# Denominators' PSUM bank from a ring of three, and the four engines' steps in another order

### What does this kernel compute?

```python
def ffn(x):                       # M = 64, INNER = 16
    s = einsum('btd,dm->btm', x, Win) + bin_
    h = relu(s[..., None] * W1 + b1)
    g = einsum('btmh,mh->btm', h, W2) + b2
    return einsum('btm,md->btd', g, Wout) + bout

def attn(x):                      # 16 heads of 32
    q, k, v = split(x @ w_attn, 3)
    q, k = elu(q) + 1, elu(k) + 1
    # causal: S += k v^T, z += k at each token
    num, den = q . S, sum(q * z)
    return (num / (den + 1e-6)) @ w_proj

x = x + 0.5 * ffn(layernorm(x))
x = x + attn(layernorm(x))
x = x + 0.5 * ffn(layernorm(x))
```

### What does the change do?

`("den", j, 0)` is given a bank out of `RING` alone instead of out of all seven, and `("xT", j + 1, 0)` comes one place later in the ring's order. On TensorE `channels(j + 1, 0)` moves behind `scores(j, 1)`. ScalarE, VectorE and GpSimd do the same steps in another order: on ScalarE the copies `key` and `values` come ahead of `normalise(L2, j + 1, 0)` and those of later tiles shift; on VectorE the `transposed(1, j + 2, ...)` steps are spread among the projections, two `hidden` steps come ahead of the first `mask`, and `hidden(j, 5)` ahead of `update(j, 0)`; on GpSimd the `bias` steps go between the `mask` steps. Nothing is added or left out. Below, the later part of VectorE's list is cut.

```diff
@@ -218,14 +218,15 @@
             give(ATT + RING, ("o1", b, 0), ("o1", b, 1), ("o1", b, 2), ("o1", b, 3))
         give(ATT + RING, ("xT", 0, 0), ("xT", 0, 1), ("xT", 0, 2), ("xT", 0, 3))
         for j in range(NB + 2):
-            give(ATT + RING, ("k", j, 0), ("k", j, 1), ("q", j, 0), ("q", j, 1), ("k", j, 2), ("k", j, 3), ("q", j, 2), ("q", j, 3), ("v", j, 0), ("key", j, 0), ("den", j, 0))
+            give(ATT + RING, ("k", j, 0), ("k", j, 1), ("q", j, 0), ("q", j, 1), ("k", j, 2), ("k", j, 3), ("q", j, 2), ("q", j, 3), ("v", j, 0), ("key", j, 0))
+            give(RING, ("den", j, 0))
             if on(j - 1) or on(j + 2):
                 give_all("in", j, 0)
             give(ATT + RING, ("v", j, 1))
             give_all("sc", j, 0)
-            give(RING, ("v", j, 2), ("up", j, 0), ("key", j, 1), ("v", j, 3), ("xT", j + 1, 0))
+            give(RING, ("v", j, 2), ("up", j, 0), ("key", j, 1), ("v", j, 3))
             give_all("sc", j, 1)
-            give(RING, ("y", j, 0), ("up", j, 1), ("key", j, 2))
+            give(RING, ("xT", j + 1, 0), ("y", j, 0), ("up", j, 1), ("key", j, 2))
             give_all("sc", j, 2)
             give(RING, ("y", j, 1), ("up", j, 2), ("xT", j + 1, 1))
             give_all("sc", j, 3)
@@ -392,37 +393,41 @@
             for j in range(NB + 2):
                 if on(j):
                     zsum(j, 0)
-                if on(j - 1):
-                    bias(0, j - 1, 0)
-                if on(j):
                     zsum(j, 1)
                     zsum(j, 2)
                     zsum(j, 3)
-                if on(j + 2):
-                    bias(1, j + 2, 0)
-                    bias(1, j + 2, 1)
-                    bias(1, j + 2, 2)
+                if on(j - 1):
+                    bias(0, j - 1, 0)
                 if on(j):
                     mask(j, 0, 0)
                     mask(j, 0, 2)
+                if on(j + 2):
+                    bias(1, j + 2, 0)
+                if on(j):
+                    mask(j, 1, 0)
+                    mask(j, 1, 2)
+                if on(j + 2):
+                    bias(1, j + 2, 1)
+                if on(j):
+                    mask(j, 2, 0)
+                    mask(j, 2, 2)
+                if on(j + 2):
+                    bias(1, j + 2, 2)
                 if on(j - 1):
                     bias(0, j - 1, 1)
-                if on(j):
-                    mask(j, 1, 0)
-                    mask(j, 1, 2)
-                    mask(j, 2, 0)
-                    mask(j, 2, 2)
-                if on(j - 1):
                     bias(0, j - 1, 2)
-                    bias(0, j - 1, 3)
                 if on(j):
                     mask(j, 3, 0)
                     mask(j, 3, 2)
+                if on(j - 1):
+                    bias(0, j - 1, 3)
+                if on(j + 2):
+                    bias(1, j + 2, 3)
+                if on(j):
                     rstds(L3, j)
                 if on(j + 3):
                     rstds(L1, j + 3)
                 if on(j + 2):
-                    bias(1, j + 2, 3)
                     rstds(L2, j + 2)
 
 
@@ -562,28 +567,29 @@
             for j in range(NB + 2):
                 if on(j):
                     project(j, 1, 0)
+                if on(j + 2):
+                    normalise(L1, j + 2, 0)
+                if on(j):
                     project(j, 1, 1)
                     project(j, 0, 0)
+                if on(j + 2):
+                    normalise(L1, j + 2, 1)
+                if on(j):
                     project(j, 0, 1)
                 if on(j + 2):
-                    normalise(L1, j + 2, 0)
+                    normalise(L1, j + 2, 2)
                 if on(j):
                     project(j, 1, 2)
+                if on(j + 2):
+                    normalise(L1, j + 2, 3)
+                if on(j):
                     project(j, 1, 3)
-                if on(j + 2):
-                    normalise(L1, j + 2, 1)
-                    normalise(L1, j + 2, 2)
-                if on(j):
                     project(j, 0, 2)
-                if on(j + 2):
-                    normalise(L1, j + 2, 3)
-                if on(j):
                     project(j, 0, 3)
-                if on(j + 1):
-                    normalise(L2, j + 1, 0)
-                if on(j):
                     key(j, 0)
                     values(j, 0)
+                if on(j + 1):
+                    normalise(L2, j + 1, 0)
                 if on(j - 1) or on(j + 2):
                     ff_bias(j)
                     hidden(j, 0)
@@ -606,45 +612,45 @@
                     hidden(j, 7)
                 if on(j):
                     ysplit(j, 0)
+                    key(j, 1)
                 if on(j - 1) or on(j + 2):
                     hidden(j, 8)
-                if on(j):
-                    key(j, 1)
+                    hidden(j, 9)
+                if on(j):
                     score(j, 1, 0)
                     score(j, 1, 2)
                 if on(j - 1) or on(j + 2):
-                    hidden(j, 9)
                     hidden(j, 10)
+                if on(j + 1):
+                    channels(j + 1, 0)
                 if on(j):
                     values(j, 3)
-                if on(j + 1):
-                    channels(j + 1, 0)
-                if on(j):
                     ysplit(j, 1)
                 if on(j - 1) or on(j + 2):
                     hidden(j, 11)
+                if on(j + 1):
+                    normalise(L2, j + 1, 1)
                 if on(j):
                     score(j, 2, 0)
                     score(j, 2, 2)
+                if on(j - 1) or on(j + 2):
+                    hidden(j, 12)
+                if on(j):
                     key(j, 2)
                 if on(j - 1) or on(j + 2):
-                    hidden(j, 12)
                     hidden(j, 13)
-                if on(j + 1):
-                    normalise(L2, j + 1, 1)
                 if on(j):
                     ysplit(j, 2)
-                if on(j - 1) or on(j + 2):
-                    hidden(j, 14)
                 if on(j + 1):
                     normalise(L2, j + 1, 2)
+                    channels(j + 1, 1)
                 if on(j):
                     score(j, 3, 0)
                     score(j, 3, 2)
                 if on(j + 1):
-                    channels(j + 1, 1)
                     normalise(L2, j + 1, 3)
                 if on(j - 1) or on(j + 2):
+                    hidden(j, 14)
                     hidden(j, 15)
                 if on(j):
                     ysplit(j, 3)
@@ -843,36 +849,39 @@
                     project(j, 1, 0)
                     project(j, 0, 0)
                     zsum(j, 0)
+                if on(j + 2):
+                    transposed(1, j + 2, 0)
+                if on(j):
                     project(j, 0, 1)
+                if on(j + 2):
+                    transposed(1, j + 2, 1)
                 if on(j) and carries(j):
                     carry(j, 0)
                 if on(j):
                     project(j, 1, 1)
+                if on(j + 2):
+                    transposed(1, j + 2, 2)
+                if on(j):
+                    project(j, 1, 2)
                     zsum(j, 1)
-                    project(j, 1, 2)
+                    project(j, 1, 3)
                 if on(j) and carries(j):
                     carry(j, 1)
-                if on(j + 2):
-                    transposed(1, j + 2, 0)
-                    transposed(1, j + 2, 1)
-                if on(j):
-                    project(j, 1, 3)
+                if on(j):
                     zsum(j, 2)
                 if on(j) and carries(j):
                     carry(j, 2)
                 if on(j):
+                    project(j, 0, 2)
+                if on(j + 2):
+                    transposed(1, j + 2, 3)
+                if on(j):
                     zsum(j, 3)
-                    project(j, 0, 2)
+                    project(j, 0, 3)
                 if on(j) and carries(j):
                     carry(j, 3)
-                if on(j + 2):
-                    transposed(1, j + 2, 2)
-                if on(j):
-                    project(j, 0, 3)
                 if on(j + 3):
                     stats(L1, j + 3, 0)
-                if on(j + 2):
-                    transposed(1, j + 2, 3)
                 if on(j):
                     rec(j)
                 if on(j + 3):
@@ -880,19 +889,19 @@
                     stats(L1, j + 3, 2)
                 if on(j - 1) or on(j + 2):
                     hidden(j, 0)
+                    hidden(j, 1)
                 if on(j):
                     mask(j, 0, 1)
+                if on(j - 1) or on(j + 2):
+                    hidden(j, 2)
+                if on(j):
                     mask(j, 0, 3)
                 if on(j - 1) or on(j + 2):
-                    hidden(j, 1)
-                    hidden(j, 2)
                     hidden(j, 3)
                     hidden(j, 4)
```

(64 more changed lines are left out.)

### Where does the old version spend its time?

The page is one execution under the profiler, slowest core; times in us unless marked ns, Lnnn a source line. Parts: engine busy times, 40 slices in busy tenths (PEclk is TensorE's granted clock), DMA queues, the critical chain, the costliest instruction groups (busy, mean ns, idle before and its releaser), DMA issues.

```text
span 2358.3 us, 74773 instructions
## 1 busy us (share of the span) xinstructions
PE 2272.6 (96%) x32578; PEld 1767.1 (75%) x32578; DVE 1932.4 (82%) x3346; ACT 1425.8 (60%) x2267; POOL 810.8 (34%) x864
## 2 busy tenths in 40 slices
PE   3999999999999999999999999999999999999995
PEld 2777777777777777777777777777777777777774
DVE  6679888888888889888889888879888889887766
ACT  5556657556556556657566657556657566657554
POOL 5233233333233333233333233333233333233222
PEclk7999999999999999999999999999999999999997
DMA  5001101111111111112111101111111111101111
GB/s 175 20 20 38 53 24 57 56 56 37 40 37 56 56 56 38 51 25 56 56 56 38 56 21 56 55 56 37 53 23 56 56 56 38 56 21 39 38 38 37
DMA packets 49656, 111.52 MB, mean 47 GB/s; under 512 B 8241, under 2 KB 10289, under 8 KB 45234
## 3 DMA queue, kind: packets, MB, share of 16 engines
q1 hardware_dynamic: 49330, 106.74, 15.3%
HBM read 72.12 MB, written 34.60 MB: 45 GB/s over the span
## 4 chain that ended last, share of the span: by engine, by line
PE 94%; DVE 2%; issue 1%; SPq 1%; ACT 0%; DMA 0%; POOL 0%; DVEq 0%; ACTq 0%; POOLq 0%
PE bank L1011 39%; PE att L1011 24%; PE att L1127 6%; PE att L1152 6%; PE att L1040 6%; PE att L1069 3%; PE bank L1078 2%; PE att L1143 2%; PE bank L1115 2%; PE bank L1163 1%; PE bank L1069 1%; DVE acc_psum L717 1%; PE att L1095 1%; PE bank L1095 1%; DMA qT<-in_L_attn_w_attn_dram 0%
## 5 line engine op out<-in xcount | busy, mean ns | idle before, releaser
L458 ACT ACTIVATE xhat<-res,nmr,rstd 128x512 f32<-128x512 f32 x384 | 302.6, 809 | 361.8 <-DVE nmr L687 290.6
L475 ACT ACTIVATE ffr<-ffs,b1c,w1c 128x512 f32<-128x512 f32 (+2 forms) x544 | 424.4, 805 | 19.6 <-DVE acc_psum L717 13.3
L717 DVE SCALAR_TENSOR_TENSOR acc_psum<-ffr,w2c,acc_psum 128x512 f32<-128x512 f32 (+2 forms) x510 | 378.8, 743 | 48.6 <-ACT ffr L475 27.3
L371 POOL TENSOR_SCALAR_AFFINE_SELECT A<-A 128x512 f32<-128x512 f32 x256 | 156.6, 635 | 711.2 <-ACT A L435 711.2
L360 POOL TENSOR_TENSOR res<-res,hbout 128x512 f32<-128x512 f32 x256 | 351.8, 1391 | 4.0 <-ACT xhat L458 3.4
L679 DVE BATCH_NORM_STATS2 st<-res 128x6 f32<-128x512 f32 x384 | 260.6, 679 | 16.4 <-DMA res<-in_L_attn_x_dram 10.8
L367 POOL TENSOR_TENSOR A<-qT,A 128x512 f32<-128x512 f32 x128 | 165.2, 1294 | 240.2 <-DVE zc L762 116.4
L1011 PE MATMUL att<-xh,wa_h 128*128 128x512 f32 x584 | 233.4, 400 | 1.9 <-DVE xl L696 1.9
L1011 PE MATMUL att<-xl,wa_h 128*128 128x512 f32 x584 | 231.3, 396 | 0.0
L1011 PE MATMUL att<-xh,wa_l 128*128 128x512 f32 x584 | 231.2, 396 | 0.0
L338 POOL TENSOR_SCALAR nmr<-mv 128x4 f32<-128x4 f32 x96 | 21.9, 228 | 555.4 <-DVE mv L681 555.4
(11 more groups left out here) (142 smaller groups left out, 5149.1 us busy)
## 6 DMA issues: line engine op xcount, KB each, us to landing
xf<-scratch SPq DMA_DIRECT2D x128, 256.0 KB, 4.5
res<-in_L_attn_x_dram SPq DMA_DIRECT2D x31, 1024.0 KB, 5.3
out_dram<-res SPq DMA_DIRECT2D x31, 1024.0 KB, 5.7
scratch<-rden SPq DMA_DIRECT2D x128, 8.0 KB, 1.7
res<-in_L_attn_x_dram SPq DMA_DIRECT2D x4, 256.0 KB, 3.1
kT<-in_L_attn_w_attn_dram SPq DMA_DIRECT2D x1, 1024.0 KB, 5.5
qT<-in_L_attn_w_attn_dram SPq DMA_DIRECT2D x1, 1024.0 KB, 11.0
v<-in_L_attn_w_attn_dram SPq DMA_DIRECT2D x1, 1024.0 KB, 14.3
```

The costliest lines, as they stand in the source:

```text
L371: eng.affine_select(out=A[:, h, :, :], in_=A[:, h, :, :], compare_op=ALU.is_ge, fill=0.0, base=0, pattern=[[0, 4], [1, P]], channel_multip ...
L458: eng.activation(xhat[t % 2][:, :], res[b % SLOTS][:, t, :], ACT.Identity, bias=nmr[:, n, b % 2, t:t + 1], scale=rstd[:, n, b % 2, t:t + 1 ...
L475: eng.activation(ffr[i % 2][p, w], ffs[p, w], ACT.Relu, bias=b1c[p, i:i + 1], scale=w1c[p, i:i + 1]).then_inc(s_hr, 1)
L717: eng.scalar_tensor_tensor(psum[p, w], r[p, w], w2c[p, i:i + 1], psum[p, w], ALU.mult, ALU.add).then_inc(s_hm, 1)
```

### How long did it take before?

| | |
|---|---|
| median of 3 runs | 2358.32 us (2357.66 to 2359.26) |
| profiled execution | 2360.11 us, its span 2358.3 us |
| TensorE matmuls busy | 2272.6 us, 96% of the span |
| TensorE weight loads busy | 1767.1 us, 75% |
| VectorE busy | 1932.4 us, 82% |
| ScalarE busy | 1425.8 us, 60% |
| GpSimd busy | 810.8 us, 34% |
| chain that ended last | TensorE 94% |

### What was expected?

The prediction took TensorE to bound the kernel, busy for 2272.6 of 2358.3 us. Saving 7.1 us on the wait for the denominators' read and giving back 0.6 made 2351.8 us, range 2348.0 to 2356.5.

### Did it help?

About level: a run takes 0.29% less time than it did.

The kernel after takes 2352.15 us (median of 9 runs, 2351.4 to 2354.59) against 2358.93 us before (9 runs, 2355.48 to 2362.89), a ratio of 0.9971 (95% interval 0.9962 to 0.9981). The profiled execution took 2354.59 us, its span 2352.4 us. TensorE is busy for as long as before (2272.2 us), so what went is idle time and time between steps.

What follows compares the result with a forecast made beforehand.

Steps and rivals of the forecast that it cites:

- The wait for the denominators' bank: In the loop, TensorE's feed-forward input matmuls stop waiting for the denominators' read: 16 x 0.44 = 7.1 us saved.
- The other moves: The remaining reordered steps, said to lie on engines that have slack; no size of their own given.
- The second tile's scores: On TensorE, scores start about 0.5 us earlier; some rounds may wait 0.05 us for y, 1 us over 32 rounds.
- The way to the other side: VectorE's new order delays y's low part 0.3 us; 32 rounds lose 9 to 13 us, 2362 us; chance slower 0.07.
- The sum: Time of the whole kernel: 2358.3 - 7.1 + 0.6 = 2351.8 us.

### Why the prediction hit the time, and where its reasons were wrong

The prediction was 2351.8 us and 2352.15 was measured, but the sum behind it was one gain of 7.1 us and nothing else that counts. The measured outcome has two gains and a loss of similar size. The main cause is that TensorE, busy 96% of the time, loses less time at two places: it no longer waits for the denominators' PSUM bank in every second round, and the second tile's steps are shorter in every round, since a transposition now stands between its scores and its attend step. With the denominators' bank alone drawn from all seven again the changed kernel takes 2359.0 us, and with the one transposition alone put back ahead of scores 2366.1 us; either undoes the whole gain (2358.9 us before; up to 5.8 us of the second number are stalls between matmuls that no wait explains). VectorE's new order takes about 7 us of it back: with one scan put back to where it stood, the changed kernel takes 2345.4 us. The old kernel with only the new bank and the moved transposition takes 2350.05 us (2359.94 before, timed with it), so the rest of the reordering brought nothing that can be told from noise.

- **The wait for the denominators' bank goes, 16 x 0.44 = 7.1 us, all of it on the path.** Right as a part. Applied alone to the kernel before, the new bank gave 2350.6 us against 2359.9, with 16 x 0.49 = 7.8 us in the steps of TensorE; taken out of the changed kernel, it cost 6.9 us. But in the changed kernel the denominators' step on TensorE did not fall from 1.50 to 1.01 us in odd rounds, as it did with the bank alone, it fell to 1.37, since the matmuls now waited for GpSimd's product of q and z.
- **"The other moves change steps of engines that have slack."** This step failed. VectorE was busy 82% and GpSimd 34% of the span, but a chain runs through both: VectorE's scan of k, its last step of q, GpSimd's product of the two, the denominators' matmuls. The chain that ended last went from 94% TensorE to 50% TensorE and 31% VectorE. In the new order the fourth scan overlaps a GpSimd instruction and takes 1.97 instead of 1.28 us, so the last product ends 0.36 to 0.43 us late for TensorE, in all rounds: the denominators' step grew from 1.01 to 1.44 us in the 16 even rounds, where the bank was never waited for. With the scan back ahead of the q step the odd rounds read 1.01 us again; in even rounds the scan met another product and 1.38 us stayed. So about half of the loss is shown by that run, and the other half is read from the trace.
- **The second tile's scores start about 0.5 us earlier, "so some rounds may wait 0.05 us or so", and nothing is gained.** This step failed too. I asked what scores would wait for and not what attend, behind it, already waited for. The trace of before had it, below the size that its table of waits lists: the second half of attend began 0.59 us after the first, right behind GpSimd's last mask, against 0.43 us where the masks were ready. With the transposition between scores and attend the tile's steps are 0.37 us shorter, in every round, 11.8 us in all. In the old kernel that move alone took 0.34 us off the odd rounds, and undone in the changed kernel it put 0.31 us on. The wait for the mask is 0.16 us of it; what shortens the other steps was not traced.
- **The way to the other side, a low part of y that comes 0.3 us late in each round.** It did not come about in the changed kernel. It exists, though: with the transposition moved and all other orders old, scores waited 0.2 us for it in the 16 even rounds, and that kernel took 2354.9 us. With the new orders of the other engines this wait is gone, about 3 us in all; which of their moves does it was not tried.
- **The sum.** It counted 1 us of loss in the text and 0.6 in the sum, which changes nothing. By the steps of TensorE it should have read: bank -7.8 us, second tile -11.8, late product +12.6 (16 x 0.36 and 16 x 0.43), second half of the feed-forward input matmuls in even rounds +1.6, together -5.4 us; the loop was 7.0 us shorter, and the rest is in single rounds. That the prediction hit is thus partly luck: a gain it did not see and a loss it did not see were nearly equal.

### What carries over to other kernels?

On an engine that is 96% busy, read the start-to-start time of each step against the same step where nothing holds it up; gaps of 0.1 to 0.2 us that repeat in 32 rounds are worth 3 to 6 us each and may be missing from a table of waits, as the mask's 0.16 us was here. An engine with idle time is not free to be reordered: follow the chain through it to the bounding engine, and look at what its instructions will overlap with. When several orders change together, a total that agrees with one part's price says little; take that part alone into the old kernel and out of the new one, and both numbers have to agree.

### What did the runs show of the hardware?

- A VectorE scan (128x512, both inputs kT) that overlapped a GpSimd product of two SBUF tensors took 1.97 to 2.10 us in three cases read here, against medians of 1.22 and 1.28 us for the two forms, and ended 1.08 to 1.09 us after the GpSimd instruction did.
- TensorE stalled for 0.14 to 1.0 us between two matmuls that wait for nothing, at the same place of a round, in 34 of 80 even rounds of five kernels, each time when an instruction packet of 16 KB had come 0.25 to 1.2 us ahead of that step and never when it came behind its start. The stalls add up to 8.2 us in the old kernel with bank and transposition, 7.9 in the changed one with the transposition put back, 2.1 in the changed kernel and nothing in the old one with the bank alone, though these kernels' instructions are nearly the same. The Trainium skill, page "Advanced Engine Details and Errata", section "ISA Cache", says that an engine's instructions are cached in lines of 16 KB, 256 instructions; the packets agree (257 of them carry 4.21 MB in the kernel before). Why a packet that comes early goes with a stall stays open. The stalls bound what can be told from one kernel's time here: two parts of a change need not add. The bank alone gave 9.4 us and the transposition alone 5.1, and both together 9.9.
